# Attention scores from six bfloat16 products of three-part splits, with one score pass and transposed exponentials in the second layer

## What was changed

The queries and keys of all 16 heads are now projected by one matmul each, and each float32 value is split into three bfloat16 parts. For a pair of heads, a `stack` step multiplies these parts by 0/1 selection matrices (`spread`), which place six copies of the parts of each head on 48 of 64 rows, so that one bfloat16 matmul over these rows sums six products of parts: first with first, first with second, second with first, second with second, first with third, third with first. ScalarE and VectorE take turns at copying the result out of PSUM. In the first layer both score passes stay, in bfloat16, and the row maximum rides on two further rows (`mparts` splits it in two parts). In the second layer there is one pass of scores, with queries on the rows and the sign turned; VectorE adds the bias and takes the minimum in one instruction, ScalarE takes the exponential (`exp1`), TensorE transposes it in float32 (`tp`) and ScalarE copies it out. The values' matmul has 32 weight columns instead of 9. The written orders of all engines are new.

```diff
+Q_PARTS = ((0, 1, 3), (2, 4), (5,))
+K_PARTS = ((0, 2, 5), (1, 4), (3,))
...
-        sQ = (sb("sQ0", [P, G, T]), sb("sQ1", [P, G, HALVES * P]))
-        sK = (sb("sK0", [P, G, T]), sb("sK1", [P, G, T]))
-        maxP = sb("maxP", [P, G, HT, P])
-        vAug = sb("vAug", [P, HALVES, NT, H, VW])
+        PAIRS = H // 2
+        stack0 = sb("stack0", [P, PAIRS, 2, T], BF16)
+        stack1 = sb("stack1", [P, PAIRS, HALVES, HW + P], BF16)
+        q32 = gateT[:], sb("q32", [P, P])[:]
+        k32 = sb("k32", [P, HW])
+        qpart = [sb(f"qpart{i}", [P, T], BF16) for i in range(3)]
+        kpart = [sb(f"kpart{i}", [P, T], BF16) for i in range(3)]
+        maxq = sb("maxq", [P, G, 2, HT, 2])
+        maxP = sb("maxP", [P, 2, 2 * HT, P], BF16)
+        nmax = sb("nmax", [P, HALVES * PAIRS, 2])
...
+        biased_s = [ssm[:, 2 * i:2 * i + 2, :] for i in range(4)]
...
-                def queries_and_keys(l, a, g):
+                def queries_and_keys(l, a):
                     kT = keys_in(l, a)
-                    pe.wait_ge(pads_ready[l], 3 if l == 0 else 2)
-                    ring_wait(pe, ("qk", l, a, g))
-                    bank, nq = ring_bank(("qk", l, a, g)), P * ntiles(l)
-                    nc.tensor.matmul(ps[:, bank, 0:HW], wkp[:, P * g:P * (g + 1)], kT, start=True, stop=True,
-                                     skip_group_check=True)
+                    pe.wait_ge(pads_ready[l], 6 if l == 0 else 4)
+                    ring_wait(pe, ("qk", l, a))
+                    bank, nq = ring_bank(("qk", l, a)), P * ntiles(l)
+                    nc.tensor.matmul(ps[:, bank, 0:HW], wkp[:], kT, start=True, stop=True)
                     if l == 1:
                         pe.wait_ge(own_ready, a + 1)
-                    nc.tensor.matmul(ps[:, bank + 1, 0:nq], wqp[:, P * g:P * (g + 1)],
-                                     ownT[:, tile(a)] if l else kT, start=True, stop=True,
-                                     skip_group_check=True).then_inc(qk_ps[l], 1)
+                    nc.tensor.matmul(ps[:, bank + 1, 0:nq], wqp[:], ownT[:, tile(a)] if l else kT, start=True, stop=True)\
+                        .then_inc(qk_ps[l], 1)
+
+                def spread_pair(l, a, t):
+                    if (l, a, t) == (0, 0, 0):
+                        pe.wait_ge(pads_ready[0], 18)
+                    pe.wait_ge(k_head[l], 2 * a + 2)
+                    pe.wait_ge(k_rest[l], 2 * a + 2)
+                    pe.wait_ge(q_parts[l], a + 1)
+                    ring_wait(pe, ("stack", l, a, t))
+                    bank, r, e = ring_bank(("stack", l, a, t)), slice(32 * (t % 4), 32 * (t % 4) + 32), t // 4
+                    ks, qs = half(a), queries(l, a)
+                    for i in range(3):
+                        nc.tensor.matmul(ps[:, bank, 0:HW], spread[r, e, 1, i, :], kpart[i][r, ks], start=(i == 0),
+                                         stop=(i == 2), skip_group_check=True)
+                    for i in range(3):
+                        ins = nc.tensor.matmul(ps[:, bank, HW:HW + qs.stop - qs.start], spread[r, e, 0, i, :],
+                                               qpart[i][r, qs], start=(i == 0), stop=(i == 2), skip_group_check=True)
+                    ins.then_inc(stack_ps[l], 1)
...
-                    for i, c in tiles_:
-                        n = keys_of(l, i)
+                        for i, c in tiles_:
+                            n = keys_of(0, i)
+                            for j in (0, 1):
+                                r = rows_of(j, 48)
+                                ins = nc.tensor.matmul(ps[:, bank + j, c:c + n], stack0[r, t, 1, tile(i)],
+                                                       stack0[r, t, 0, 0:n], start=False, stop=True,
+                                                       skip_group_check=True)
+                    else:
                         for j in (0, 1):
-                            r = rows_of(2 * p + j)
-                            ins = nc.tensor.matmul(ps[:, bank + j, c:c + n], sQ[l][r, g, tile(i)],
-                                                   sK[l][r, g, T - n:T] if l else sK[l][r, g, 0:n], start=l == 1,
-                                                   stop=True, skip_group_check=True)
+                            r, n = rows_of(j), keys_of(1, a)
+                            o = ps[:, bank + j, 0:n].rearrange("p (b k) -> p b k", b=a + 1)
+                            ins = nc.tensor.matmul(o, stack1[r, t, 1 - a, HW:HW + P], stack1[r, t, 1 - a:2, 0:HW],
+                                                   start=True, stop=True, skip_group_check=True)
                     ins.then_inc(s1_ps[l], 1)
 
                 def turn_maxima(l, a, g):
-                    pe.wait_ge(max_done[l], fills_for(l, a, g))
+                    pe.wait_ge(turn_in, G * a + g + 1)
                     small_bank("turn", l, a, g)
-                    turn_tiles(SMALL_BANK, [maxP[:, g, i, :] for i in range(ntiles(l))], small_ps)
+                    for i in range(2 * HT):
+                        ins = nc.tensor.matmul(ps[:, SMALL_BANK, tile(i)], maxP[:, g % 2, i, :], ident_bf[:], start=True,
+                                               stop=True, skip_group_check=True)
+                    ins.then_inc(small_ps, 1)
 
                 def unit_scores(l, u):
-                    a, g, part, p = units[l][u]
-                    pe.wait_ge(small_free, small("turn", l, a, g))
-                    ring_wait(pe, ("unit", l, u))
-                    bank, q = ring_bank(("unit", l, u)), queries(l, a)
-                    for kt, c, w in blocks(l, a, part):
+                    a, g, part, p = units[0][u]
+                    t = 2 * g + p
+                    pe.wait_ge(small_free, small("turn", 0, a, g))
+                    ring_wait(pe, ("unit", 0, u))
+                    bank, q = ring_bank(("unit", 0, u)), queries(0, a)
+                    for kt, c, w in blocks(0, a, part):
                         for j in (0, 1):
-                            r = rows_of(2 * p + j)
-                            ins = nc.tensor.matmul(ps[:, bank + j, c:c + w], sK[l][r, g, tile(key_place(l, kt))],
-                                                   sQ[l][r, g, q.stop - w:q.stop], start=True, stop=True,
+                            r = rows_of(j)
+                            ins = nc.tensor.matmul(ps[:, bank + j, c:c + w], stack0[r, t, 0, tile(kt)],
+                                                   stack0[r, t, 1, q.stop - w:q.stop], start=True, stop=True,
                                                    skip_group_check=True)
-                    ins.then_inc(s2_ps[l], 1)
+                    ins.then_inc(s2_ps[0], 1)
+
+                def turn_weights_of_keys(f):
+                    a, t, _ = fills[1][f]
+                    pe.wait_ge(exp1_done, f + 1)
+                    ring_wait(pe, ("tp", f))
+                    bank = ring_bank(("tp", f))
+                    for j in (0, 1):
+                        for w in range(HT * (a + 1)):
+                            ins = nc.tensor.transpose(ps[:, bank + j, tile(w)], biased_s[f % 4][:, j, tile(w)], ident[:])
+                    ins.then_inc(tp_ps, 1)
...
-                            ins = nc.tensor.matmul(ps[32 * j:32 * j + VW, O_BANK, end - w:end],
-                                                   vAug[:, l, key_place(l, kt), 4 * g + j, :], probs[:, j, c:c + w],
+                            ins = nc.tensor.matmul(ps[32 * j:32 * j + 32, O_BANK, end - w:end],
+                                                   values_of(l, kt, 4 * g + j), probs[:, j, c:c + w],
...
-                def keys(l, a, g):
+                    for qk, parts in enumerate((Q_PARTS, K_PARTS)):
+                        for i, places in enumerate(parts):
+                            for r in places:
+                                o = spread[:, :, qk, i, :].rearrange("p e (j r i) -> p e j r i", j=2, r=8)[:, :, :, r, :]
+                                nc.scalar.copy(o, row32[:].rearrange("p (e j i) -> p e j i", e=2, j=2))\
+                                    .then_inc(pads_ready[0], 1)
+
+                def keys(l, a):
                     act.wait_ge(small_free, small("bvec"))
-                    act.wait_ge(qk_ps[l], G * a + g + 1)
-                    ks = half(1 - a) if l else half(a)
-                    nc.scalar.activation(sK[l][:, g, ks], ps[:, ring_bank(("qk", l, a, g)), 0:HW], ACT.Identity,
-                                         bias=bvec[:, g, 2 * l + 1:2 * l + 2], scale=1.0).then_inc(k_ready[l], 1)
+                    act.wait_ge(qk_ps[l], a + 1)
+                    if 2 * l + a:
+                        act.wait_ge(*((k_rest[l], 2) if a else (k_rest[0], 4)))
+                        if (l, a) == (1, 0):
+                            act.wait_ge(stack_ps[0], HALVES * PAIRS)
+                    bank = ring_bank(("qk", l, a))
```

(136 more changed lines are left out.)

302 lines of the change are left out of this document (151 added, 151 removed).

## What the kernel has to compute

```python
# layer 0, inside the branch that becomes g
scores = jnp.einsum('bhqd,bhkd->bhqk', q, k) / hd ** 0.5
scores = jnp.where(causal, scores, -jnp.inf)
attn = jax.nn.softmax(scores, axis=-1)
o = jnp.einsum('bhqk,bhkd->bhqd', attn, v)
...
# layer 1, the branch that becomes s
scores = jnp.einsum('bhnd,bhnod->bhno', q, K_all) * scale
scores = scores + pos_bias.T[None, :, None, :]
scores = jnp.where(valid[None, None], scores, -jnp.inf)
alpha = jax.nn.softmax(scores, axis=-1)
out = jnp.einsum('bhno,bhnod->bhnd', alpha, V_all)
flat = out.transpose(0, 2, 1, 3).reshape(Bx, Nx, Dx)
gate = jax.nn.sigmoid(x @ Wgate.T + bgate)
return flat * gate @ Wout.T + bout
```

## The kernel as it stood

| what | value |
|---|---|
| time, median of 2 runs | 289.51 us (287.46 to 291.57) |
| time of the profiled execution | 279.53 us |
| span of its slowest core (core 4) | 277.7 us |
| spans of the 8 cores | 269.6 to 277.7 us |
| mean granted TensorE clock of core 4 | 0.902 of full speed |
| busy: TensorE matmul / weight load | 256.2 us (92%) / 182.2 us (66%) |
| busy: VectorE / ScalarE / GpSimd | 175.4 (63%) / 147.1 (53%) / 44.6 us (16%) |
| TensorE's share of the chain that ended last | 78% |

### Profiler output for the unedited kernel

The page is one execution under the profiler, slowest core; times in us unless marked ns, Lnnn a source line. Parts: engine busy times, 40 slices in busy tenths (PEclk is TensorE's granted clock), DMA queues, the critical chain, the costliest instruction groups (busy, mean ns, idle before and its releaser), DMA issues.

```text
span 277.7 us, 5170 instructions; the slowest of 8 cores (269.6 to 277.7 us)
## 1 busy us (share of the span) xinstructions
PE 256.2 (92%) x1902; PEld 182.2 (66%) x1902; DVE 175.4 (63%) x441; ACT 147.1 (53%) x231; POOL 44.6 (16%) x76
## 2 busy tenths in 40 slices
PE   0699799999899999999999989999799989999995
PEld 0555465544445544678687778998587638977884
DVE  5468944969957724745548861257756697367555
ACT  3218243342532445889897486234466205887870
POOL 2520153140215030501312130010000000000000
PEclk9999855699955757999999999999689999999999
DMA  5896000000000000000000079996000000000000
GB/s 144 207 306 214 10 0 0 2 1 2 1 0 0 2 1 0 2 0 2 0 2 0 6 109 285 304 296 194 28 2 0 4 0 2 0 4 2 2 1 21
DMA packets 8619, 14.98 MB, mean 54 GB/s; under 512 B 1010, under 2 KB 1914, under 8 KB 8594
## 3 DMA queue, kind: packets, MB, share of 16 engines
q1 hardware_dynamic: 8594, 14.65, 19.0%
HBM read 14.47 MB, written 0.17 MB: 53 GB/s over the span
## 4 chain that ended last, share of the span: by engine, by line
PE 78%; DVE 11%; issue 4%; ACT 2%; POOL 2%; DMA 1%; DVEq 0%; POOLq 0%; ACTq 0%
PE ps L771 14%; PE ps L653 14%; PE ps L635 10%; PE ps L738 9%; PE ps L677 7%; PE ps L742 6%; PE ps L536 4%; PE ps L591 3%; PE ps L544 2%; PE ps L595 2%; DVE ps L1169 2%; DVE maxP L1164 2%; PE ps L790 1%; PE ps L795 1%; DMA xcur<-in_x 1%
## 5 line engine op out<-in xcount | busy, mean ns | idle before, releaser
L771 PE MATMUL ps<-w2s,mid 128*128 128x128 f32 x384 | 54.4, 280 | 0.0
L771 PEld LDWEIGHTS ps<-w2s,mid 128*128 128x128 f32 x384 | 49.8, 192 | 6.3 <-issue 3.4
L653 PE MATMUL ps<-sQ,sK 32*128 32x128 f32 (+1 forms) x384 | 43.8, 377 | 1.1 <-DVE maxP L1164 0.5
L635 PE MATMUL ps<-sK,sQ 32*128 32x256 f32 (+3 forms) x192 | 41.4, 533 | 1.3 <-DVE maxP L1169 0.9
L653 PEld LDWEIGHTS ps<-sQ,sK 32*128 32x128 f32 x384 | 33.3, 218 | 12.2 <-issue 8.5
L912 ACT ACTIVATE mid<-ps,rest 128x256 f32<-128x256 f32 x64 | 28.3, 474 | 18.3 <-PE ps L738 18.2
L870 ACT ACTIVATE probs_all<-ps 128x768 f32<-128x768 f32 (+1 forms) x24 | 20.7, 879 | 30.3 <-PE ps L653 30.2
L1164 DVE TENSOR_REDUCE maxP<-ps 128x2 f32<-128x256 f32 (+3 forms) x32 | 25.5, 822 | 16.9 <-PE ps L635 16.4
L738 PE MATMUL ps<-h2T,w1s 128*128 128x256 f32 x128 | 35.5, 393 | 0.1
L1044 POOL TENSOR_TENSOR ssm<-ssm 128x512 f32<-128x512 f32 x16 | 20.3, 1266 | 69.1 <-DVE ssm L1268 69.1
L1325 DVE SCALAR_TENSOR_TENSOR acc<-ps,wts,acc 128x128 f32<-128x128 f32 x46 | 14.6, 346 | 19.4 <-PE ps L771 18.1
(11 more groups left out here) (192 smaller groups left out, 323.6 us busy)
## 6 DMA issues: line engine op xcount, KB each, us to landing
w1s<-in_w SPq DMA_DIRECT2D x16, 256.0 KB, 6.9
w2s<-in_w SPq DMA_DIRECT2D x16, 256.0 KB, 10.0
bias_kT<-scr SPq DMA_DIRECT2D x4, 1024.0 KB, 14.4
rest<-in_rest SPq DMA_DIRECT2D x1, 472.0 KB
front<-in_front SPq DMA_DIRECT2D x1, 309.0 KB, 5.1
bias_kT<-in_pos_biasT SPq DMA_DIRECT2D x1, 289.0 KB
xcur<-in_x SPq DMA_DIRECT2D x1, 256.0 KB, 3.1
rowb<-in_rows SPq DMA_DIRECT2D x1, 256.0 KB, 5.0
```

What stands on the lines that cost most here:

```text
L635: ins = nc.tensor.matmul(ps[:, bank + j, c:c + n], sQ[l][r, g, tile(i)], sK[l][r, g, T - n:T] if l else sK[l][r, g, 0:n], start=l == 1, st ...
L653: ins = nc.tensor.matmul(ps[:, bank + j, c:c + w], sK[l][r, g, tile(key_place(l, kt))], sQ[l][r, g, q.stop - w:q.stop], start=True, stop=True,
L771: ins = nc.tensor.matmul(ps[:, out_bank(l, a, e), tile(i)], mid[:, m + P * i:m + P * (i + 1)], w2s[:, e, ft, :], start=(ft == 0 and i == 0 ...
```

## Measured

Change in run time: -8.0%.

| what | before | after |
|---|---|---|
| time, median (lowest to highest) | 290.63 us (10 runs, 287.25 to 292.52) | 265.60 us (13 runs, 264.36 to 286.90) |
| ratio to before | | 0.920 (0.914 to 0.925) |
| profiled execution | 279.53 us | 265.59 us |
| spans of its 8 cores | 269.6 to 277.7 us | 258.5 to 263.8 us |
| mean granted clock of its slowest core | 0.902 | 0.856 |

By this ratio the change makes the kernel 8.0% faster; the medians over all executions lie 25.0 us apart, 8.6%. In some executions, before and after the change, the cores of one die, or of both, run at a lower clock and the time is some per cent longer (286.9 us once after the change, 319.1 us once for the kernel before, up to 296.8 us in the experiments), and the ratios and their intervals leave such executions out.

The account below looks back on a forecast made before the run. The prediction took TensorE to bound the kernel: 101 us removed against 77 added, 24 us less, of which 23 reach the end. Likeliest time 266 us, with 8 chances in 10 between 247 and 285.

Parts of the forecast that it names:

- The main cause: Whole kernel: TensorE sets the time, busy 256 of 278 us, so work shed there counts until another engine takes over.
- Removed: TensorE: two float32 score passes, 43.8 and 41.4 us, and three quarters of query and key projections, 101 us in all.
- Scores in bfloat16: TensorE, both layers: the remaining 53,248 columns in one bfloat16 pass, taken as 28 us between 17 and 46.
- Selection: TensorE: 43,008 columns of added matmuls placing the parts, 37 us at the mask matmuls' price, taken as 26 us.
- Transposes: TensorE, second layer: 96 added float32 instructions at 0.24 us, the price for output tiles, adding 23 us.
- lower bound for all scores: TensorE, both layers: remaining bfloat16 score columns at a quarter of the old float32 price would take 17 us.
- I let 23 us reach the end: Whole kernel: of 24 us less on TensorE, 23 us were expected to shorten the time.
- the other side: TensorE: mask-price matmuls, waits on PSUM copies and falling clock; over 106 us added, about 294 us; slower by over 2%: 0.09.
- VectorE level: VectorE, 175 us busy, stays about level: bias additions go, copies and splits come.
- ScalarE gaining 20 us: ScalarE, 147 us busy, gains about 20 us and stays below TensorE.

## Looking back

### Why the prediction was right, and where two of its errors met

The prediction said that TensorE sets the time, that the change takes 101 us from it and gives 77 back, and that 23 us of the difference reach the end, for 266 us. Measured were 265.6 us.

**The main cause holds.** The scores of both layers cost TensorE 85.2 us in float32 and 27.9 us in bfloat16, where the second layer also has one pass instead of two. And TensorE paced the kernel: on the slowest core of a usual execution it had 58.5 of the 60 us of the chain from 40 to 100 us. With the first layer's scores alone put back into float32 the kernel took 281.7 us, 16.1 more; with the second layer's attention alone put back to two float32 passes and no transposes it took 272.7 us, 7.1 more. Together that is 23.2 of the 25.0 us between the medians. The new order of the steps alone is not the cause: the run with float32 scores in the first layer kept it, and with it only 8.9 us of the gain. The two sizes hold for the slowest core. On the median of the eight cores the whole change gained 11.8 us (273.0 to 261.2 in the profiled executions), and the two undoings cost 14.0 and 7.7 us. So what else came with the change has effects of its own, which no run separates.

**The sum, term by term** (from the pages of the profiled executions). Removed: 85.2 us of scores, as read, and the projections went from 21.4 to 6.3 us, 15.1 where 16 were said. Scores in bfloat16: 28 said, 27.9 measured. Selection: 26 said, 28.7 measured. Both were picked, the first between bounds of 17 and 46 us and the second below 37, with no row that gave the value, so that they lie this close is luck. Transposes: 23 said, 13.4 measured. This term was mis-sized: 0.24 us was the price of a transpose of an output tile, where one or two follow one another; here it is four or eight, at 0.14 us each, though one of them still lasts 276 ns. The terms as measured come to 30.3 us, and the total of TensorE's busy time fell by 27.9 us where 24 were said. The difference lies in groups that the prediction left alone: the expert products took 8.0 us less (108.4 to 100.4) and all others 10.4 us more.

**The size of a score pass in float32.** The same first-layer scores took 22.5 us in bfloat16 and 56.6 in float32, a ratio of 2.5. The prediction's lower bound for all scores, 17 us, had a quarter of the old price, and no run here shows a quarter. The Trainium skill, "FP8 and Floating Point Precision", section TensorE Precision Notes, gives true float32 four passes through the array; in busy time the ratio is lower here, and the measurement decides. The clock differed between the two runs (0.79 in float32, 0.56 in bfloat16, from 40 to 100 us), so the ratio at one clock is not shown.

**"I let 23 us reach the end", nearly all of the relief, was wrong as a step, and two errors met in it.** The step took its terms from a page on which the slowest core had a clock of 0.902. In a usual execution of the kernel before, one of the eight cores ran at half the clock from about 40 to 100 us, was busy on TensorE for 267.4 us and ended at 288.5 us, while its neighbour at 0.937 ended at 269.8 us. Against the slowest core after, which has the same clock as that one (0.856 against 0.858), TensorE lost 39.1 us of busy time (267.4 to 228.3) and the span 24.7 us (288.5 to 263.8). So the relief was larger than forecast, and only 24.7 / 39.1 = 63% of it came through, where the prediction had 23 of 24. A relief taken too small and a share taken too large gave nearly the right product: that the time came out at 266 us is in part luck.

**Where the rest went.** In the first layer TensorE and VectorE now share the limit. From 40 to 100 us the low-clock core had 33.2 us of VectorE work in 60 before; after, it is 49.8, and the chain that ended last has 35.5 us of TensorE, 15.5 of VectorE and 6.3 of ScalarE there. Matmuls added in that layer cost nothing: with the second score pass issued twice the kernel took 264.0 us. Selection matmuls taken away bring little in either layer. With two thirds of them left out the kernel took 260.4 us, 5.2 us less: 3.9 us in the first layer, where they had been busy 8.5 us, and 1.3 us in the second, where it was 5.7. Transposes added in the second layer are paid: issued twice, they took 10.2 us more and the kernel 274.5 us, 8.9 us more. They lie in the chain between the exponential and the values' matmul, so whether TensorE's busy time or that chain sets the pace in the second layer stays open. No run made VectorE faster, so its part in the first layer is read from the chain and not tried.

**The clock, the condition of the other side.** The prediction named a falling clock as a way to 294 us. It did fall on the median of the eight cores, from 0.919 to 0.867, and no core had a mean above 0.884 any more. On the slowest core it did not, against a usual execution (0.858 before, 0.856 after). It did not lead to a longer time. All eight cores end within 258.5 and 263.8 us, where they were spread from 269.8 to 288.5 us. That half the clock is nearly enough for the smaller work fits this; no run changed the clock alone. The median core gained 11.8 us (273.0 to 261.2), the slowest of a usual execution 24.7, and the slowest is the metric. So about half of the gain is that no core falls far behind the others any more, and the prediction, which sized one core's work, had no such step.

**The other engines.** VectorE level: right, 175.4 to 177.0 us. ScalarE gaining 20 us: wrong, 147.1 to 150.0 us. Its new copies and exponentials came, but its table loads fell from 33 to 17 at 1.283 us each, 20.5 us less; with the second layer's attention and its order as before there were 25. Nothing hung on it, since ScalarE does not set the time.

### What to carry to other kernels

Where TensorE paces a kernel and float32 matmuls have few rows, splitting the operands into bfloat16 parts and stacking the products along the unused rows can pay even after the selection matmuls that place them: here 57.3 us less of scores stood against 28.7 us of selection and, for the pass left out in the second layer, 13.4 us of transposes. Read the spans and clocks of all cores before sizing a gain: the metric is the slowest core, one page may show a lucky execution, and a change can gain twice as much on the slowest core as on the median one, as here, where the spread of the spans went from 18.7 to 5.3 us. After such a relief, try both directions: added matmuls cost nothing in the first layer and taking some away still brought 3.9 us for 8.5. A mark between the stages, such as the copy used here, shows which of them a gain comes from.

### What the runs showed of the hardware

- The granted clock was at half in a stage full of matmuls. On core 1 of the kernel before, TensorE had instructions in hand for 20.00 of 20 us (60 to 80 us) at a clock of 0.50; 12.8 us of them were one group, float32 matmuls on 32 of 128 rows. Just there core 0, with the same program, had 0.91. With 48 or 64 rows in float32 in the changed kernel, all eight cores had mean clocks from 0.909 to 0.940 in four executions; whether the rows are the cause is not shown.
- More TensorE work in the first layer went with a higher clock: 0.56 to 0.65 from 40 to 100 us with the second pass doubled, 0.79 with both passes in float32. The doubled pass left the time at 264.0 us.
- A float32 transpose of 128 x 128 is one instruction and takes 0.14 us of busy time in a row of four or eight (13.4 us for 96); a float32 product of that size is two instructions and takes 0.28 us (53.4 us for 384 instructions, 192 products, in the second expert product).
